# A deformable sampling kernel: select masks kept in PSUM, one addition on GpSimd, TensorE waiting for the selects

## The edit

The relu writes its mask back into the offset convolution's own PSUM tile, after the tanh has read it, and the predicated copies read the mask there; `pick` is gone. TensorE may start the next x or y offset convolution when the select that reads the tile is done, where before it waited for the tanh. The last addition of the x interpolation moves from VectorE to GpSimd, whose program, with its edge fills, is laid out anew along the steps. Since the x mask no longer covers the padding columns, the left copy takes the first column's value in a second small instruction, and the selects leave out the edge columns.

```diff
-        pick = sb("pick", [P, NT, 2, G, WP])
...
+        picked = [v_near, v_corner]
...
-            def lay_slots(b, freed):
+            def lay_first(b, slots):
 
                 laid = b * FILLS + ROW_ABOVE
-                for u in range(NX):
-                    freed(u)
+                for u in slots:
                     lay_slot(u, laid + u + (u > 0))
                     if u == 0:
                         lay_row(ring[:, 0, UP, 0, 1:W + 1], 0, laid + 1)
+
+            def x_lerp(n, u):
+
+                a, t = u % NX, u % NT
+                pool.wait_ge(v_xprod, n + 1)
+                base, pair = flat(ring[:, a, UP:MID + 1]), flat(near[:, t, 0:2])
+                nc.gpsimd.tensor_tensor(pair, base, pair, ALU.add).then_inc(v_xlerp, 1)
 
             root(1, False)
             pool.wait_ge(mean_ready, 1)
             pool.wait_ge(root_done, 1)
             lay_row(beyond, 0, 0)
-            lay_slots(0, lambda u: None)
-            lay_row(beyond, QR - 1, SLOT_5)
-            with pool.Fori(0, B) as b:
-                n = b * STEPS
-                pool.wait_ge(samp_done, n + STEPS - NX + CREDIT)
-                lay_row(ring[:, NX - 1, DOWN, G - 1, 1:W + 1], QR - 1, b * FILLS + SAMPLES_BELOW)
-                root(b + 2, True)
-                pool.wait_ge(mean_ready, b + 2)
-                pool.wait_ge(root_done, b + 2)
-                pool.wait_ge(moved[0], (uses(b, 0, 0, NU) + 1) * MOVED)
-                lay_row(beyond, 0, b * FILLS + ROW_BELOW)
-                lay_slots(b + 1, lambda u: pool.wait_ge(samp_done, n + STEPS - NX + u + 1 + CREDIT))
-                pool.wait_ge(dn_last[(U - 1) % NU], (uses(b, ITERS - 1, U - 1, NU) + 1) * LAST)
-                lay_row(beyond, QR - 1, b * FILLS + FILLS + SLOT_5)
+            lay_first(0, range(NX))
+
+            def step(b, i, u, s, fresh):
+                n = b * STEPS + i * U + u
+                if s == STEPS - 2:
+
+                    pool.wait_ge(v_xlerp, n)
+                    root(b + 2, True)
+                    pool.wait_ge(mean_ready, b + 2)
+                    pool.wait_ge(root_done, b + 2)
+                    pool.wait_ge(moved[0], (uses(b, 0, 0, NU) + 1) * MOVED)
+                    lay_row(beyond, 0, b * FILLS + ROW_BELOW)
+                    pool.wait_ge(samp_done, n - 1 + CREDIT)
+                    lay_first(b + 1, range(NX - 3))
+                    pool.wait_ge(fills, b * FILLS + FILLS + SLOT_5 - 3)
+                x_lerp(n, u)
+                if s == STEPS - 1:
+                    pool.wait_ge(samp_done, n + CREDIT)
+                    pool.wait_ge(v_xlerp, n + 1)
+                    lay_first(b + 1, range(NX - 3, NX - 1))
+                    pool.wait_ge(fills, b * FILLS + FILLS + SLOT_5 - 1)
+                if s == 0 and not fresh:
+                    pool.wait_ge(samp_done, n + CREDIT)
+                    pool.wait_ge(v_xlerp, n + 1)
+                    lay_first(b, range(NX - 1, NX))
+                if s == LAG:
+                    if not fresh:
+                        pool.wait_ge(dn_last[(U - 1) % NU], (uses(b - 1, ITERS - 1, U - 1, NU) + 1) * LAST)
+                    pool.wait_ge(v_xlerp, n + 1)
+                    lay_row(beyond, QR - 1, b * FILLS + SLOT_5)
+                    pool.wait_ge(fills, b * FILLS + SAMPLES_BELOW)
+                if s == STEPS - NX + 1:
+                    pool.wait_ge(samp_done, n + CREDIT)
+                    pool.wait_ge(v_xlerp, n + 1)
+                    lay_row(ring[:, NX - 1, DOWN, G - 1, 1:W + 1], QR - 1, b * FILLS + SAMPLES_BELOW)
+                    pool.wait_ge(fills, b * FILLS + ROW_BELOW)
+
+            images(pool, step)
...
-                nc.scalar.activation(flat(near[:, t])[:, :, 1:G * WP],
-                                     flat(ring[:, u % NX])[:, :, 0:G * WP - 1], ACT.Copy).then_inc(left_done, 1)
+                nc.scalar.activation(near[:, t, :, :, 2:WP], ring[:, u % NX, :, :, 1:WP - 1], ACT.Copy)
+
+                nc.scalar.activation(near[:, t, :, :, 1:2], ring[:, u % NX, :, :, 2:3], ACT.Copy).then_inc(left_done, 1)
...
-                    lo, hi = (1, W - 1) if k == 0 else (0, W)
                     act.wait_ge(off_mm[k], n + 1 + CREDIT)
                     if k == 0 and s == 0:
                         act.wait_ge(off_bias_set, (b + 1) * 2)
                     if k == 1 and s == STEPS - 1:
                         scale_offsets(b + 2)
-                    edge = k == 1 and s in (0, STEPS - 1)
-                    nc.scalar.activation(pick[:, t, k, :, 1 + lo:1 + hi], p_off[k][:, :, lo:hi], ACT.Relu,
-                                         bias=bias[:, k:k + 1], scale=-0.5).then_inc(edge_seq if edge else pick_done[k], 1)
                     nc.scalar.activation(shift[:, t, k, :, 1:W + 1], p_off[k][:, :, 0:W], ACT.Tanh,
                                          bias=bias[:, k:k + 1], scale=-0.5).then_inc(tanh_done[k], 1)
+                    act.wait_ge(tanh_done[k], n + 1 + CREDIT)
+
+                    edge = k == 1 and s in (0, STEPS - 1)
+                    nc.scalar.activation(p_off[k][:, :, 0:W], p_off[k][:, :, 0:W], ACT.Relu,
+                                         bias=bias[:, k:k + 1], scale=-0.5).then_inc(edge_seq if edge else pick_done[k], 1)
                     if edge:
 
                         act.wait_ge(edge_seq, b * 2 + (1 if s == 0 else 2))
                         r, g, right = (0, 0, 1.0) if s == 0 else (QR - 1, G - 1, 0.0)
-                        nc.scalar.activation(pick[r * C:(r + 1) * C, t, 1, g, 1:W + 1], ones[r * C:(r + 1) * C, 0:W],
+                        nc.scalar.activation(p_off[1][r * C:(r + 1) * C, g, 0:W], ones[r * C:(r + 1) * C, 0:W],
                                              ACT.Copy, scale=right).then_inc(pick_done[1], 1)
                 for k in range(2):
-                    act.wait_ge(tanh_done[k], n + 1 + CREDIT)
                     nc.scalar.activation(shift[:, t, k, :, 1:W + 1], shift[:, t, k, :, 1:W + 1], ACT.Abs,
...
-                    pe.wait_ge(tanh_done[k], n + CREDIT)
+                    pe.wait_ge(picked[k], n + CREDIT)
                     conv(p_off[k], k, ring[:, a, UP], ring[:, a, DOWN]).then_inc(off_mm[k], 1)
...
+            dve.sem_inc(v_near, CREDIT)
+            dve.sem_inc(v_corner, CREDIT)
...
                 hold(dve, "dve", left_done, n + 1)
                 hold(dve, "dve", pick_done[0], n + 1)
-                nc.vector.copy_predicated(
-                    flat(near[:, t])[:, :, 0:G * WP - 1],
-                    flat(pick[:, t, 0:1]).bitcast(u32)[:, :, 0:G * WP - 1].broadcast_to([P, 3, G * WP - 1]),
-                    flat(ring[:, a])[:, :, 1:G * WP]).then_inc(v_near, 1)
+                to_right = p_off[0][:, :, 1:W - 1].bitcast(u32).rearrange("p (k g) w -> p k g w", k=1)
+                nc.vector.copy_predicated(near[:, t, :, :, 2:W], to_right.broadcast_to([P, 3, G, W - 2]),
+                                          ring[:, a, :, :, 3:W + 1]).then_inc(v_near, 1)
                 if before:
                     y_diff(n - 1, u - 1)
 
-                hold(dve, "dve", v_near, n + 1)
+                hold(dve, "dve", v_near, n + 1 + CREDIT)
                 hold(dve, "dve", pick_done[1], n + 1)
-                nc.vector.copy_predicated(ring[:, a, UP, :, 1:W + 1], pick[:, t, 1, :, 1:W + 1].bitcast(u32),
+                to_below = p_off[1][:, :, 0:W].bitcast(u32)
+                nc.vector.copy_predicated(ring[:, a, UP, :, 1:W + 1], to_below,
                                           ring[:, a, DOWN, :, 1:W + 1]).then_inc(v_centre, 1)
-                nc.vector.copy_predicated(near[:, t, 0, :, 1:W + 1], pick[:, t, 1, :, 1:W + 1].bitcast(u32),
+                nc.vector.copy_predicated(near[:, t, 0, :, 1:W + 1], to_below,
                                           near[:, t, 2, :, 1:W + 1]).then_inc(v_corner, 1)
...
-                dve.wait_ge(v_corner, n + 1)
+                dve.wait_ge(v_corner, n + 1 + CREDIT)
...
-                dve.wait_ge(v_xprod, n + 1)
-                nc.vector.tensor_tensor(pair, base, pair, ALU.add).then_inc(v_xlerp, 1)
```

More of the change, by code:

```diff
@@ L330, in _ @@
                 nc.gpsimd.memset(t[:], 0.0).then_inc(pads_ready, 1)
-            nc.gpsimd.memset(pick[:], 0.0).then_inc(pads_ready, 1)
-            pool.wait_ge(pads_ready, 3)
-            nc.gpsimd.memset(pick[:, :, 0, :, 1:2], 1.0).then_inc(pads_ready, 1)
             nc.gpsimd.memset(minus_half[:], -0.5).then_inc(pads_ready, 1)
             nc.gpsimd.memset(ones[:], 1.0).then_inc(pads_ready, 1)
-            pool.wait_ge(pads_ready, 6)
+            pool.wait_ge(pads_ready, 4)
             def root(images, again):
@@ L444, in _ @@
                                      accum_out=sq_dev[:, q:q + 1]).then_inc(stat_seq, 1)
-            act.wait_ge(pads_ready, 6)
+            act.wait_ge(pads_ready, 4)
             act.wait_ge(weights_ready, 1)
```

## What the kernel has to compute

```python
# x: (8, 32, 384, 384) float32; gn: group norm, 16 groups of 2 channels, no affine
v = gn(x)
off = (sigmoid(conv2d(v, w_off, b_off)) - 0.5) * 2.0      # 3x3, 64 channels: x and y offset, each within (-1, 1)
ix = reflect(column - offx);  iy = reflect(row - offy)    # in pixels, one pair for each channel's plane
wx, wy = ix - floor(ix), iy - floor(iy)
sampled = v00*(1-wy)*(1-wx) + v01*(1-wy)*wx + v10*wy*(1-wx) + v11*wy*wx
return x + conv2d(sampled, w_dcn, b_dcn)                  # 3x3, 32 channels
```

## Where the time went without the edit

| engine or line | what | busy us | mean us of one |
|---|---|---|---|
| VectorE | all, 95% of the span | 5108.9 | |
| TensorE | all, 87% | 4700.4 | |
| ScalarE | all, 64% | 3445.7 | |
| GpSimd | all, 5% | 246.4 | |
| L701 VectorE | x select, 2,313 elements | 1058.2 | 2.756 |
| L710, L712 VectorE | y selects, centre and corner, 768 elements | 399.8, 393.3 | 1.041, 1.024 |
| L721, L726, L735 VectorE | x difference, product, addition, 1,544 elements | 676.6, 676.5, 677.9 | 1.762, 1.762, 1.765 |
| L671, L678, L689 VectorE | y difference, product, addition, 772 elements | 366.8, 367.4, 367.7 | 0.955, 0.957, 0.958 |
| L658 VectorE | result, 768 elements | 389.2 | 1.014 |

### Profiler output for the unedited kernel

How to read it: one execution, slowest core, us unless ns; L and a number is a source line. 1 busy time by engine, 2 the same in 40 slices (tenths; PEclk the granted TensorE clock), 3 DMA queues, 4 the chain that set the end, 5 groups by cost and what they waited for, 6 DMA issues and landing times.

```text
span 5384.5 us, 93779 instructions
## 1 busy us (share of the span) xinstructions
PE 4700.4 (87%) x27996; PEld 2164.6 (40%) x27996; DVE 5108.9 (95%) x4012; ACT 3445.7 (64%) x4253; POOL 246.4 (5%) x111
## 2 busy tenths in 40 slices
PE   4888898889888898888888888888888888888887
PEld 2344343434444444344443344343444444443433
DVE  8999999999999999999999999999999999999998
ACT  6666656666566665666656666566655766566664
POOL 1000020000100002000010001100010000100001
PEclk9999999999999999999999999999999999999999
DMA  7889878888698977889778887788877898788886
GB/s 234 202 207 213 189 177 213 210 208 204 172 215 208 218 188 176 201 212 215 193 180 205 212 210 192 183 211 213 209 188 190 209 217 212 176 199 207 211 212 169
DMA packets 678175, 1084.88 MB, mean 201 GB/s; under 512 B 118208, under 2 KB 562592, under 8 KB 677792
## 3 DMA queue, kind: packets, MB, share of 16 engines
q1 hardware_dynamic: 636320, 929.92, 73.2%
q10 hardware_dynamic: 41472, 151.01, 9.8%
HBM read 625.91 MB, written 150.99 MB: 144 GB/s over the span
## 4 chain that ended last, share of the span: by engine, by line
PE 41%; issue 21%; DVE 14%; SPq 11%; DMA 7%; ACT 3%; POOL 1%; DVEq 1%; POOLq 0%; ACTq 0%
PE p_off L529 26%; PE p_out L529 15%; DMA samp_dn<-samp 7%; DVE near L701 4%; DVE near L712 3%; SPq L243 3%; DVE samp L689 2%; DVE near L726 2%; ACT near L405 1%; ACT pick L477 1%; SPq L292 1%; SPq L290 1%; SPq L304 1%; SPq L291 1%; SPq L285 1%
## 5 line engine op out<-in xcount | busy, mean ns | idle before, releaser
L529 PE MATMUL p_off<-ring,wt 128*64 128x384 f32 x18432 | 3060.7, 487 | 28.9 <-issue 21.9
L529 PE MATMUL p_out<-samp_up,wt 128*64 128x384 f32 x4608 | 1693.5, 520 | 587.6 <-DMA samp_dn<-samp 390.6
L529 PEld LDWEIGHTS p_off<-ring,wt 128*64 128x64 f32 x18432 | 1423.2, 137 | 1590.2 <-issue 1381.0
L529 PE MATMUL p_out<-samp_dn,wt 128*64 128x384 f32 x4608 | 1697.7, 521 | 0.0
L477 ACT ACTIVATE pick<-p_off,bias 128x764 f32<-128x764 f32 (+1 forms) x768 | 688.8, 897 | 1060.7 <-PE p_off L529 1060.6
L405 ACT ACTIVATE near<-ring 128x2313 f32<-128x2313 f32 x385 | 822.2, 2136 | 744.5 <-DVE samp L689 743.4
L529 PEld LDWEIGHTS p_out<-samp_up,wt 128*64 128x64 f32 x4608 | 640.5, 145 | 1544.0 <-issue 1378.3
L701 DVE COPY_PREDICATED near<-pick,ring 128x2313 f32<-128x2313 uint32 x384 | 1058.2, 2756 | 165.5 <-ACT pick L477 163.7
L479 ACT ACTIVATE shift<-p_off,bias 128x768 f32<-128x768 f32 x768 | 686.7, 894 | 0.0
L735 DVE TENSOR_TENSOR near<-ring,near 128x1544 f32<-128x1544 f32 x384 | 677.9, 1765 | 0.1
L721 DVE TENSOR_TENSOR near<-near,ring 128x1544 f32<-128x1544 f32 x384 | 676.6, 1762 | 0.1
(11 more groups left out here) (48 smaller groups left out, 590.2 us busy)
## 6 DMA issues: line engine op xcount, KB each, us to landing
ring<-in_x SPq DMA_DIRECT2D x3079, 144.0 KB, 3.8
out<-res SPq DMA_DIRECT2D x1536, 96.0 KB, 3.2
stat_in<-in_x ACTq DMA_DIRECT2D x288, 512.0 KB, 4.7
samp_up<-samp SPq DMA_DIRECT2D x384, 289.5 KB, 3.9
samp_dn<-samp SPq DMA_DIRECT2D x384, 289.5 KB, 4.7
samp_up<-samp SPq DMA_DIRECT2D x760, 48.2 KB, 4.6
samp_dn<-samp SPq DMA_DIRECT2D x760, 48.2 KB, 4.7
ring<-in_x SPq DMA_DIRECT2D x36, 512.0 KB, 4.8
```

The source lines that it names most:

```text
L529: mm = nc.tensor.matmul(dst[half * HALF:(half + 1) * HALF, g, 0:W], wt[:, conv_no, dx, :], src[:, g, dx:dx + W], start=(dx == 0), stop=(dx ...
```

## Measured

The edit cost 3.2% of the run time.

The changed kernel took 5598.40 us (median of 4 runs, 5586.76 to 5607.83) against 5434.07 us for the kernel before: 1.032 times the time before, 95% interval 1.025 to 1.039. It is slower by 3.2%, or 164 us.

A forecast was written before the change was run, and what follows sets the result against it. It took VectorE, 95% busy at 13.02 us a step, and two loops beside it as bounds; +0.45 us on most of 384 steps, partly hidden, gave +0.2 a step, 80 us: 5,515 us, range 5,370 to 5,640.

The forecast's parts named there:

- a loop that spans two steps: Sample end through output convolution, offset convolutions, y mask and centre select to sample end: 26.0 before, 26.9 us after, 13.45 a step.
- VectorE's saved time: One 1.77 us addition taken from VectorE, at best 1.68 us a step or 645 us, was to become idle.
- second loop: Through ScalarE: sample end, left copy, tanh, relu, select, next sample; 12.9 to 13.0 us a step, as long as VectorE's old pace.
- partly hidden, gives +0.2 us a step: The sum: 0.45 us longer on most of 384 steps, partly hidden, leaves +0.2 us a step, 80 us.
- The addition on GpSimd: 1,544 elements on GpSimd need 3 to 3.5 us, about covered by the output addition and next x select, 3.7 us.
- strongest way to the other side: VectorE had lacked slack to catch up after a late mask; steps fall to about 13.5 us, time to 5,310; faster 0.24.
- first stage of 60 us: Start of the run, about 60 us, left out when the prediction put a step at 13.9 us over 384 steps.
- TensorE's wait for the selects: TensorE's new wait before offset convolutions has slack: the x select ends some 5 us before TensorE is free.

## Afterwards

### Why the prediction was right in direction and too small

**The main cause, shown.** The mask that VectorE selects by comes one ScalarE instruction later, because the relu is now written into the convolution's own PSUM tile and must follow the tanh that reads it. That lies on a loop that spans two steps: sample, transfer to the shifted copies, output convolution, two offset convolutions, mask, selects, sample. The proof is the kernel before with nothing changed but that order (and TensorE's wait moved from the tanh to the relu): it took 5596.65 us against 5390.57, 1.035 times the time before, and the whole change 1.032 times. The other way round, the changed kernel with its selects reading the convolution's own values right behind the tanh, and a relu of the same size writing to a spare tile, took 5359.82 us, 0.993 times the time before (its samples are not the reference's).

**The loops were found.** The prediction forecast 5,515 us, 80 us more; the time rose by 164 us and stayed inside its range. It built this loop from one stretch of the timeline and put the delay at 0.9 us in two steps; measured, the time from the y convolution's end to the centre select went from 1.83 to 2.66 us, 0.83 us. It forecast slower for this reason, and VectorE's saved time did turn into idle time: busy 5108.9 to 4491.8 us, idle ahead of the x select 165.5 to 967.3 us. It named a second loop, from a sample's end through ScalarE's copy of the left neighbours, tanh and relu to the select and the next sample, at 12.9 to 13.0 us a step. That holds too: in the changed kernel the 194 steps whose mask waited for that copy have a median of 13.0 us.

**The step that failed: "partly hidden, gives +0.2 us a step".** The mask's 0.83 us per two steps is 0.41 us a step, 159 us, and in the profiled executions all of it shows in the step, which got 0.55 us longer (two steps from 27.57 to 28.68 us; by the medians, 164 us in 384 steps, it is 0.43). The prediction took the loop and VectorE for equally long, at 13.0 us a step, from a quiet stretch of a few steps, so it let VectorE's old work hide half of the delay. Two terms made the loop look that short: it counted 0.9 us for the y mask, the length of the relu, where the centre select started 1.83 us behind the y convolution's end, and 3.9 us for the output convolution, where the mean is 4.43. With these the loop took 27.57 us in two steps before the change, not 26.0, and VectorE had only 26.3 to 26.6 us of work in them. The stretch that the prediction read already shows the hand-over, the convolution ending at 2309.99 and the select starting at 2311.85:

```profile
2302.04 7.95 PE L529 MATMUL p_off<-ring,wt 128*64 128x384 f32 x48
...
2311.85 1.02 DVE L710 COPY_PREDICATED ring<-pick,ring 128x768 f32<-128x768 uint32 x1
```

VectorE did set the short steps: 260 of 374 x selects before started right behind its own work. But a short step was made up for by a long one, in which the mask came late (114 of them, median 15.0 us), so over two steps VectorE's work hid nothing that can be seen.

**A term that the sum lacked: TensorE's clock.** In the profiled executions the output convolution grew from 4.43 to 4.71 us though not an instruction of it changed, 0.28 us in two steps, 54 us in all. The time at 1.2 GHz went from 334 to 589 us. The 334 is the low end for the kernel before: worked out from the granted clock of each run, its eight runs beside the experiments spent 333 to 443 us at 1.2 GHz, and the four runs of the changed kernel 558 to 617. The typical cost is therefore somewhat under 54 us. Two stretches of 4 us at the start of an output convolution in the changed kernel show the effect; the column PEclk (1.00 and 0.63) is the granted clock as a share of 2.4 GHz:

```profile
core 0: us, PE busy (x) PEld busy (x) DVE busy (x) ACT busy (x) POOL busy (x), PEclk, DMA share, GB/s
2409.26:2413.26 4.00, 4.00 (x28) 1.91 (x28) 3.75 (x5) 3.84 (x5) 0.00 (x0) 1.00 1.02 222
2424.73:2428.73 4.00, 4.00 (x16) 1.66 (x18) 4.00 (x5) 2.19 (x5) 0.00 (x0) 0.63 1.08 207
```

The first convolution followed the one ahead of it at once and ran at the full clock; the second came after TensorE had waited 3.63 us for its samples, and the engine did 16 matmuls instead of 28 in the same 4 us. With the later mask such waits bunch: the steps with a wait of over 3 us ahead of the output convolution went from 35 to 115 of 374, and 98 of the 115 follow a step with a wait of under 0.5 us. With the order of tanh and relu turned alone there were 126 of them, and its four runs spent 501 to 630 us at 1.2 GHz, so the later mask by itself lowers the clock. The count of long waits is not the whole account: the kernel whose selects read right behind the tanh had only 40 of them and yet spent 417 to 493 us at 1.2 GHz, and what else lowers its clock stays open. How much of the loss would be left at a fixed clock was not tried.

**The addition on GpSimd.** The prediction put it at 3 to 3.5 us and behind two other VectorE instructions; it took 3.49 us and VectorE waited 3.6 us for it in the whole run. That was right, though it scaled from an instruction of 386 elements a partition and called it 384. The prediction did not ask whether the two engines disturb each other. With only the addition moved and the masks left in SBUF, the x select took 4.16 us instead of 2.76 and the kernel 1.029 times the time before. The Trainium skill, in "SBUF — State Buffer", "Who interferes with whom", says that a VectorE instruction with two SBUF inputs and a GpSimd instruction that reads SBUF block each other, whichever starts first holding the port, while one with a single SBUF input goes free. With the select's mask and data taken as its two inputs, these traces agree: 4.54 us when the select with its SBUF mask started 1.93 us before GpSimd was done, 2.78 us when it started behind it, and 2.754 us on average, 2.81 at most, when the mask was in PSUM. That the longer select is also what makes that kernel slower is argued, not shown alone: the centre select came 2.80 us behind the y convolution instead of 1.83, and VectorE kept nearly all its old busy time (5039.3 us of 5108.9).

**What the addition's move was worth.** While the mask is late, nothing that can be measured: with the addition back on VectorE the kernel took 1.031 times the time before (1.028 to 1.035), with it on GpSimd 1.032 (1.025 to 1.039). With the selects reading right behind the tanh and the addition on GpSimd the kernel took 5359.82 us against 5390.57 before. So the prediction's strongest way to the other side, that VectorE before had no slack to catch up after a late mask, so that steps fall to 13.5 us and the time to 5,310, had a small truth in it, but needs the mask early. (Its 13.5 us a step would by its own first stage of 60 us come to some 5,245 us.) Then the median step fell to 12.9 us from 13.4, below the 13.2 us of work that VectorE had had, and the mean hardly moved (13.7 from 13.8), for the loop through TensorE still held 27.4 us in two steps.

**TensorE's wait for the selects.** The prediction gave it no cost, since the x select ends some 5 us before TensorE is free, and that was right: the trace shows 9.2 us of TensorE ended by the x select, three times in the run, and in the kernel whose selects read right behind the tanh this wait stayed and the time fell. The Trainium skill, in "PSUM — Partial Sum Buffer", "PSUM bank collisions raise a hardware error", says that two engines must not touch one bank and partition quadrant at once, reads included. By it the select could not read the tile while the tanh does, nor TensorE write it while the select reads. No run here tries either. That the mask is late needs no such rule: the relu overwrites what the tanh reads, so in this place it must come second.

### What to carry to other kernels

An engine that is 95% busy need not set the pace alone. Add up the loop through the other engines over the whole run, not in one quiet stretch, and take for each hand-over the time from one instruction's end to the next one's start, not the length of what lies between. Where the mean step is longer than the busy engine's work in it, as here (13.8 us against 13.2), work taken from that engine can buy little, and time added to the hand-over ahead of it can be paid in full. Count with it what the longer waits do to TensorE's clock.

When an instruction writes in place over its own input, look at who else reads that input: the other readers move ahead of it, and whoever waits for it waits for them too. And when work is handed to GpSimd, look at which VectorE instructions run beside it and where their inputs lie.

### What the runs showed of the hardware

- GpSimd adds 128 x 1,544 float32 elements in 3.49 us, VectorE in 1.77 us. The 0.82 us for 32 x 386 elements, taken in proportion to the elements of a partition (3.3 us), foretold it well.
- A predicated copy took about as long with its mask in PSUM (2.754 us for 2,292 elements) as in SBUF (2.756 us for 2,313).
- A select with mask and data in SBUF was held up while GpSimd added: 4.16 us on average, up to 4.80, against 2.76, and 0.95 us for each us of the addition that was left when it started. The wait stands in the select's own duration, not ahead of it as idle time.
- Delaying ScalarE's mask by one instruction took TensorE's time at 1.2 GHz from 333 to 443 us, over eight runs, to 501 to 630 us, over four, with TensorE's instructions unchanged.
